# VectorE's one-hot rows as two scalar comparisons, one of them between the products, in a graph network layer

## The chip, the cores and the metric

The program runs on one core of one Trainium2 chip. The metric is the device time of one execution in microseconds (us), the median of several runs. Besides TensorE (PE; its weight loads are PEld), VectorE (DVE), ScalarE (ACT) and GpSimd (POOL), the core has SyncE (SP), which here only issues transfers.

## What is computed

A layer of a graph network over 12,500 nodes and 200,000 edges sorted by destination. Cut to what matters here:

```
h = relu(layernorm(x));  x1 = linear maps of h (64 scalars, 32 vectors of 3)   # table of 160 columns per node
weight = silu(edge_length_embedded @ W_fc1) @ W_fc2                            # 192 per edge
gs, gv = x1s[edge_src], x1v[edge_src]                                          # gather by edge
mid0a = w0 * gs * e_s                 mid0b = w3 * einsum('euc,ec->eu', gv, e_v) / sqrt(3)
mid1a = w1 * gs * e_v (3 parts)       mid1b = w2 * gv * e_s (3 parts)
agg = segment_sum(concat(mid0a, mid0b, mid1a, mid1b), edge_dst) / 4            # 384 columns per node
out = x + C_S * linear(h) + C_X * linear(linear(agg))                          # 160 columns
```

## The kernel before, in words

A prologue of some 120 us normalizes x, writes the table of x1 to HBM and works out from the destinations which windows of 128 nodes each tile of 128 edges touches. Then one loop runs over all edges. Its unit is a **pair** of two tiles (256 edges); two pairs are a **quad**, two quads the body of the loop. There are 784 pairs. The work of a pair passes through the engines:

- **POOL** (line 391) issues one indirect transfer for each tile: it reads 128 indices from SBUF (`idx`) and fetches 128 rows of the table into `G`, a ring of four pairs. It takes `g_free` ahead of each pair.
- **TensorE** maps edge lengths to hidden rows (`map_part`, line 804, once for every two quads, all at once, by `first_maps`) and hidden rows to weights (`second_map`, line 822).
- **ScalarE** scales the weights of a pair by the edge attributes into `wts` (line 461, eight activations of 96 columns; it waits for `w_ready` and `wts_free` ahead of them) and applies silu to the hidden rows (line 444).
- **VectorE** (`pair`, lines 712 to 731) waits for both gathers of the pair and for `wts_ready`. It then makes the products `dot` (line 718, 192 columns) and `prod` (line 719, 192 columns, and line 724, twice 256 columns, which the text calls the 256-column products), and the sum of `dot` over three components (line 728). This sum increments `prod_ready`. Last it makes the **one-hot rows** `hot` of the *next* pair (`make_hot`, line 709): for each of the 128 edges of a tile a row of 128 columns that is 1 where the column's number (`iota_f`) is the edge's destination in its window (`rel`). Both tiles are one tensor_tensor of 256 columns, ahead of which VectorE takes `prod_free`.
- **TensorE** multiplies `hot` by `prod` (`tile_sum`, line 893, 384 columns, once a tile), which adds the tile's edges into the sums of the current window. The first tile's product of a pair increments `prod_free`.

Where a tile enters a new window (97 times in all), VectorE makes another one-hot (`hotx`, line 680: a tensor_scalar of 128 columns with two scalars that are read from SBUF) and finishes an older window's output (lines 689 to 696); TensorE and ScalarE have work for the window as well (lines 847 to 867, 469 and 473). The further into the run, the more windows there are for each pair, since destinations are denser at low numbers.

Nothing schedules this: the order on each engine is as it is written in its block, and semaphores keep the rings apart. The tokens that matter for the change:

- `prod_free` (taken by VectorE ahead of a one-hot, three tokens at first): the one-hot that is made in pair k needs the first `tile_sum` of pair k - 2.
- `wts_free` (taken by ScalarE ahead of a pair's activations): before, given by VectorE's `make_hot`; a pair m needs that of pair m - 4.
- `len_free` (taken by SP ahead of each load of edge lengths): before, given by `tile_sum` of the second tile of pairs 0 and 1 of a body (pairs 2 and 3 give none). `first_maps` at the start of each body needs both loads.

Of the kernel before, what the change touches and what calls it, by code (L numbers as in the profile page):

```python
# [8 lines left out]
ALU = mybir.AluOpType  # L9
ACT = mybir.ActivationFunctionType  # L10
AX = mybir.AxisListType
# [3 lines left out]
P = 128  # L15
# [15 lines left out]
BT = BQ * QT  # L31
BP = BT // 2
# [19 lines left out]
def gnn_kernel(nc, x, dst_u, dst_t, src_q, attr_q, len_T, nv, wn_in, w, out):  # L52
# [7 lines left out]
    with ctx:  # L60
# [156 lines left out]
        def take(eng, s, n=1):  # L217

            eng.wait_ge(s, n).then_inc(s, -n)  # L219
# [177 lines left out]
        def _(act):  # L397
# [52 lines left out]
            act.sem_inc(wts_free, BP - 1)  # L450
# [101 lines left out]
        def _(dve):  # L552
# [155 lines left out]
            def make_hot(n, cols):  # L708
                return nc.vector.tensor_tensor(hot[:, n], iota_f[:].unsqueeze(1).to_broadcast([P, 2, P]),  # L709
                                               rel[:, cols].unsqueeze(2).to_broadcast([P, 2, P]), ALU.is_equal)  # L710

            def pair(s, h, g, round_):
                n = s * 2 + h
                for j in range(2):
                    dve.wait_ge(gathered[n * 2 + j], round_)
# [5 lines left out]
                if h:  # L721
                    op.then_inc(idx_free, 1)
                for j in range(2):
                    op = nc.vector.tensor_tensor(prod[:, n, j, :, 0:S], wts[:, n, j, :, 0:S],  # L724
                                                 G[:, n, j, 0:S].unsqueeze(1).to_broadcast([P, 4, S]), ALU.mult)
                op.then_inc(g_free, 1)
                take(dve, dot_done)
                nc.vector.tensor_reduce(prod[:, n, :, 0, S:MID], dot[:, h].rearrange("p j c u -> p j u c"),  # L728
                                        AX.X, ALU.add).then_inc(prod_ready, 1)
                take(dve, prod_free)  # L730
                make_hot((n + 1) % BP, bass.ds(g * BT + (n * 2 + 2), 2)).then_inc(wts_free, 1)
# [17 lines left out]
            def between(enter):  # L749
                nc.vector.tensor_scalar(rel[:], rel[:], -float(P), None, ALU.add)  # L750
                dve.drain()
                make_hot(0, slice(0, 2))
                entered(enter(), slice(TILES - 1, TILES), slice(NB, NB + 1))

            take(dve, prod_free)
            make_hot(0, slice(0, 2)).then_inc(wts_free, 1)
# [5 lines left out]
        def _(pe):  # L762
# [128 lines left out]
            def tile_sum(n, j, q):  # L891
                freed = {(0, 1), (1, 1)}
# [3 lines left out]
                if j == 0:  # L896
                    op.then_inc(prod_free, 1)
                elif (n, j) in freed:
                    op.then_inc(len_free, 1)
# [4 lines left out]
            def ahead(s, h):  # L904
# [6 lines left out]
                else:  # L911
                    take(pe, b_free)
                    second_map(s, 0)
# [100 lines left out]
```

## Time and profile before

| | us |
|---|---|
| median of 3 runs | 2235.45 (2234.03 to 2236.63) |
| the profiled execution, its own time | 2230.17 |
| its span | 2228.3 |
| TensorE busy | 2136.6 (96% of the span) |
| ScalarE busy | 1851.2 (83%) |
| VectorE busy | 1741.9 (78%) |
| GpSimd busy | 1598.0 (72%) |

The profiled execution takes 1.9 us more than its span, and the median is 5.3 us above the profiled execution. Busy time is the sum of the durations that the profile gives; on VectorE and ScalarE the next instruction starts some 0.08 us before the end of the one ahead of it, so the distance from start to start is what an instruction costs. POOL's busy time leaves out about 0.30 us between two gathers in which the engine waits for nothing that the profile shows ("issue").

### The profile page before, as it was taken

The numbers are of one execution on the slowest core, as the hardware profiler recorded it, in microseconds if no ns is written. First come the engines' busy times: TensorE is split into PE (matmuls) and PEld (weight loads), VectorE is DVE, ScalarE is ACT, GpSimd is POOL, SyncE is SP. The second block draws the span as 40 slices with busy tenths as digits, with TensorE's granted clock in tenths as the row PEclk, the third lists the DMA queues.
The fourth block names the chain that finished last, engine by engine and source line by source line (L and its number), as shares of the span: only waits on it lengthen the run. The fifth ranks groups of instructions, "written<-read, shape, count | busy, mean of one in ns | idle before, by whom it ended". The sixth has DMA issues, their size and how long they took to land. (4 is left out here: it accounts for less than half of the span.)

```text
span 2228.3 us, 65892 instructions
## 1 busy us (share of the span) xinstructions
PE 2136.6 (96%) x10121; PEld 1489.7 (67%) x10122; DVE 1741.9 (78%) x5505; ACT 1851.2 (83%) x7078; POOL 1598.0 (72%) x1595
## 2 busy tenths in 40 slices
PE   7979999999999999999999999999999999999998
PEld 7956666666666666666666666666666766667776
DVE  8857777777777777777778788878788888888887
ACT  5868888888888888888888888888888888888886
POOL 1057777777777777777777777777777777777764
PEclk9979999999999999999999999999999999999999
DMA  5523232232333333333333333333333333333333
GB/s 181 156 64 69 69 69 67 69 70 69 72 71 74 76 70 74 73 73 78 74 78 78 72 78 79 78 75 79 77 79 76 80 83 78 76 81 76 81 79 63
DMA packets 252917, 176.31 MB, mean 79 GB/s; under 512 B 147965, under 2 KB 223462, under 8 KB 252894
## 3 DMA queue, kind: packets, MB, share of 16 engines
q0 software_dynamic: 75792, 129.45, 23.8%
q1 hardware_dynamic: 147792, 30.28, 6.9%
q10 hardware_dynamic: 29310, 16.31, 2.6%
q8 instruction: 11, 0.18, 0.0%
q14 instruction: 12, 0.10, 0.0%
HBM read 159.80 MB, written 16.05 MB: 79 GB/s over the span
## 5 line engine op out<-in xcount | busy, mean ns | idle before, releaser
L391 POOL DMA_INDIRECT G<-x_table,idx x1568 | 1588.2, 1013 | 539.9 <-issue 390.5
L461 ACT ACTIVATE work<-bank_b,attr 128x96 f32<-128x96 f32 x6272 | 1513.2, 393 | 326.1 <-ACTq L219 313.7
L893 PE MATMUL bank_c<-work 128*128 128x384 f32 x3136 | 1183.0, 497 | 30.1 <-PEq L219 20.1
L893 PEld LDWEIGHTS bank_c<-work 128*128 128x128 f32 x3136 | 549.4, 190 | 334.2 <-issue 148.4
L822 PEld LDWEIGHTS bank_b<-wfc,hid 128*128 128x128 f32 x3148 | 548.3, 191 | 225.2 <-issue 57.7
L822 PE MATMUL bank_b<-wfc,hid 128*128 128x192 f32 x3148 | 646.3, 328 | 15.3 <-PEq L219 15.1
L724 DVE TENSOR_TENSOR work<-work,G 128x256 f32<-128x256 f32 x1568 | 592.9, 419 | 0.0
L718 DVE TENSOR_TENSOR dot<-G,work 128x192 f32<-128x192 f32 x784 | 280.7, 358 | 378.7 <-DVEq L219 331.2
L709 DVE TENSOR_TENSOR work<-iota_f,rel 128x256 f32<-128x256 f32 x785 | 327.5, 417 | 30.0 <-DVEq L219 28.8
L728 DVE TENSOR_REDUCE work<-dot 128x64 f32<-128x192 f32 x784 | 285.9, 365 | 0.0
L719 DVE TENSOR_TENSOR work<-G,work 128x192 f32<-128x192 f32 x784 | 276.0, 352 | 0.0
L444 ACT ACTIVATE hid<-bank_a 128x512 f32<-128x512 f32 x394 | 275.2, 699 | 0.0
L804 PE MATMUL bank_a<-lens,wfc 64*128 64x256 f32 (+1 forms) x1574 | 228.6, 405 | 18.3 <-PEq L219 17.0
L804 PEld LDWEIGHTS bank_a<-lens,wfc 64*128 64x128 f32 x1574 | 141.0, 187 | 73.9 <-issue 67.4
L847 PE MATMUL bank_c<-work,hotx 128*128 128x384 f32 x194 | 84.4, 517 | 1.1 <-PEq L219 1.1
L787 PE MATMUL bank_c<-wn,work 128*128 128x128 f32 (+1 forms) x588 | 78.5, 271 | 0.0
L860 PE MATMUL bank_o<-fold,aggT 96*128 96x64 f32 x588 | 77.0, 268 | 0.0
L787 PEld LDWEIGHTS bank_c<-wn,work 128*128 128x128 f32 x588 | 75.3, 196 | 0.4 <-ACT work L417 0.3
L860 PEld LDWEIGHTS bank_o<-fold,aggT 96*128 96x128 f32 x588 | 74.1, 193 | 0.0
L469 ACT COPY aggT<-bank_t 96x512 f32<-96x512 f32 x98 | 62.3, 635 | 7.4 <-ACTq L219 7.4
L867 PEld LDWEIGHTS bank_t<-ident,agg 128*96 128x96 f32 x392 | 46.5, 127 | 32.0 <-issue 19.3
L855 PEld LDWEIGHTS bank_o<-fold,aggT 96*128 96x128 f32 x196 | 32.1, 190 | 50.9 <-issue 43.1
(89 smaller groups left out, 648.1 us busy)
## 6 DMA issues: line engine op xcount, KB each, us to landing
G<-x_table,idx POOLq DMA_INDIRECT x1568
lens<-in_len_T SPq DMA_DIRECT2D x396, 20.0 KB
xin<-in_x SPq DMA_DIRECT2D x14, 560.0 KB, 5.6
x_table<-nodes SPq DMA_DIRECT2D x14, 560.0 KB, 3.3
xw<-in_x ACTq DMA_DIRECT2D x98, 80.0 KB
out<-outs ACTq DMA_DIRECT2D x97, 80.0 KB
idx<-in_src_q SPq DMA_DIRECT2D x396, 2.0 KB
attr<-in_attr_q SPq DMA_DIRECT2D x394, 8.0 KB
```

Source lines behind the costliest of these rows:

```text
L391: pool.indirect_dma_start(out=G[:, n, j, :], out_offset=None, in_=x1, in_offset=bass.IndirectOffsetOnAxis(ap=idx[:, s, h * 2 + j:h * 2 + j ...
L444: nc.scalar.activation(hid[:, s, :], bank_a[s][:], ACT.Silu).then_inc(hid_ready, 1)
L461: op = nc.scalar.activation(wts[:, r, j, c, :], bank_b[h][:, col:col + MID], ACT.Copy, scale=attr[:, s, 2 * h + j, c:c + 1])
L709: return nc.vector.tensor_tensor(hot[:, n], iota_f[:].unsqueeze(1).to_broadcast([P, 2, P]), rel[:, cols].unsqueeze(2).to_broadcast([P, 2, ...
L718: nc.vector.tensor_tensor(dot[:, h], gv, wts[:, n, :, 1:4, S:MID], ALU.mult).then_inc(dot_done, 1)
L719: op = nc.vector.tensor_tensor(prod[:, n, :, 1:4, S:MID], gv, wts[:, n, :, 0:1, S:MID].to_broadcast([P, 2, 3, V]), ALU.mult)
L724: op = nc.vector.tensor_tensor(prod[:, n, j, :, 0:S], wts[:, n, j, :, 0:S], G[:, n, j, 0:S].unsqueeze(1).to_broadcast([P, 4, S]), ALU.mult)
L728: nc.vector.tensor_reduce(prod[:, n, :, 0, S:MID], dot[:, h].rearrange("p j c u -> p j u c"), AX.X, ALU.add).then_inc(prod_ready, 1)
L787: op = nc.tensor.matmul(to[:, :, S * k:S * k + width], hT[:, b % 2, P * k:P * (k + 1)], wn[:, k, :, 0:width], start=True, stop=True, skip_ ...
L804: return nc.tensor.matmul(bank_a[s][:, a:z], wfc1[h:h + HALF, :], lens[h:h + HALF, a:z], start=True, stop=True, skip_group_check=True)
L822: op = nc.tensor.matmul(bank_b[h][:, 2 * MID * j:2 * MID * (j + 1)], hid[:, s, P * (2 * h + j):P * (2 * h + j + 1)], wfc2[:], start=True, ...
L893: op = nc.tensor.matmul(bank_c[:, bass.ds(q, 1), 0:FEAT].rearrange("p o f -> p (o f)"), hot[:, n, j, :], prod[:, n, j].rearrange("p c f -> ...
```

## The change

`make_hot` now makes one tile's rows at a time, as a tensor_scalar of 128 columns whose scalar is read from SBUF. In each pair, `prod_free` is taken and the first tile's one-hot made right behind the second 192-column product; then come the sum of `dot`, the two 256-column products, and the second tile's one-hot, which now increments `prod_ready`. `G` is given back (`g_free`) by the second 256-column product, as before. `wts_free` now comes from TensorE's `tile_sum` of the pair's second tile, and `len_free` from the first product of `second_map(s, 0)` in the middle of each quad. Initial tokens are adapted. The number of tokens per body is unchanged.

```diff
-            act.sem_inc(wts_free, BP - 1)
+            act.sem_inc(wts_free, BP)
...
-            def make_hot(n, cols):
-                return nc.vector.tensor_tensor(hot[:, n], iota_f[:].unsqueeze(1).to_broadcast([P, 2, P]),
-                                               rel[:, cols].unsqueeze(2).to_broadcast([P, 2, P]), ALU.is_equal)
+            def make_hot(n, j, col):
+                return nc.vector.tensor_scalar(hot[:, n, j, :], iota_f[:], rel[:, col], None, ALU.is_equal)
...
+                take(dve, prod_free)
+                make_hot(ahead, 0, bass.ds(g * BT + (n * 2 + 2), 1))
+                take(dve, dot_done)
+                nc.vector.tensor_reduce(prod[:, n, :, 0, S:MID], dot[:, h].rearrange("p j c u -> p j u c"),
+                                        AX.X, ALU.add)
                 for j in range(2):
                     op = nc.vector.tensor_tensor(prod[:, n, j, :, 0:S], wts[:, n, j, :, 0:S],
                                                  G[:, n, j, 0:S].unsqueeze(1).to_broadcast([P, 4, S]), ALU.mult)
                 op.then_inc(g_free, 1)
-                take(dve, dot_done)
-                nc.vector.tensor_reduce(prod[:, n, :, 0, S:MID], dot[:, h].rearrange("p j c u -> p j u c"),
-                                        AX.X, ALU.add).then_inc(prod_ready, 1)
-                take(dve, prod_free)
-                make_hot((n + 1) % BP, bass.ds(g * BT + (n * 2 + 2), 2)).then_inc(wts_free, 1)
+                make_hot(ahead, 1, bass.ds(g * BT + (n * 2 + 3), 1)).then_inc(prod_ready, 1)
...
             def tile_sum(n, j, q):
-                freed = {(0, 1), (1, 1)}
...
-                if j == 0:
-                    op.then_inc(prod_free, 1)
-                elif (n, j) in freed:
-                    op.then_inc(len_free, 1)
+                op.then_inc(wts_free if j else prod_free, 1)
...
                     take(pe, b_free)
-                    second_map(s, 0)
+                    second_map(s, 0, len_free)
```

On VectorE, in the loop over pairs, before (lines 718 to 728 are the products and the sum, line 709 the one-hot rows, with a register instruction ahead of it for the column of `rel`):

```order
L718 TENSOR_TENSOR dot<-G,work 128x192 [waits gathered1,wts_ready,gathered0]
L719 TENSOR_TENSOR work<-G,work 128x2x3x32
L724 TENSOR_TENSOR work<-work,G 128x4x64 x2
L728 TENSOR_REDUCE work<-dot 128x2x32 [waits dot_done]
L709 ISA [waits prod_free]
L709 TENSOR_TENSOR work<-iota_f,rel 128x256
L254 ISA
L254 TENSOR_LOAD row
```

The four products with two inputs from SBUF stand in a row, then the sum, then the one-hot rows. The same place now:

```order
L718 TENSOR_TENSOR dot<-G,work 128x192 [waits gathered1,wts_ready,gathered0]
L719 TENSOR_TENSOR work<-G,work 128x2x3x32
L709 ISA [waits prod_free]
L709 TENSOR_SCALAR work<-iota_f,rel 128x128
L726 TENSOR_REDUCE work<-dot 128x2x32 [waits dot_done]
L729 TENSOR_TENSOR work<-work,G 128x4x64 x2
L709 ISA
L709 TENSOR_SCALAR work<-iota_f,rel 128x128
```

The row of four products is cut in two by a one-hot and the sum, the wait for `prod_free` has moved ahead of the sum and of the 256-column products, and one instruction is two.

## Rows read from the trace of the kernel before

**Rows 1.** The page, part 1: engine, busy us, share of the span, instructions.
```profile
PE 2136.6 (96%) x10121; PEld 1489.7 (67%) x10122; DVE 1741.9 (78%) x5505; ACT 1851.2 (83%) x7078; POOL 1598.0 (72%) x1595
```

**Rows 2.** Seven eighths of the loop: stretch, us, busy us (instructions) by engine, clock, DMA share, GB/s.
```profile
129.00:391.00 262.00, 241.55 (x1005) 159.94 (x1006) 192.33 (x601) 217.57 (x861) 195.30 (x196) 0.98 0.30 67
391.00:653.00 262.00, 246.54 (x1054) 163.22 (x1053) 196.62 (x617) 216.19 (x850) 201.25 (x200) 0.99 0.30 70
653.00:915.00 262.00, 251.91 (x1115) 169.06 (x1114) 202.41 (x640) 221.37 (x869) 201.19 (x200) 1.00 0.32 73
915.00:1177.00 262.00, 254.43 (x1149) 171.91 (x1148) 205.65 (x652) 222.09 (x867) 201.34 (x200) 1.00 0.32 75
1177.00:1439.00 262.00, 258.08 (x1197) 178.18 (x1196) 210.91 (x670) 225.96 (x879) 201.36 (x200) 1.00 0.33 77
1439.00:1701.00 262.00, 258.90 (x1212) 178.86 (x1211) 210.71 (x672) 222.03 (x863) 202.22 (x197) 1.00 0.33 78
1701.00:1963.00 262.00, 260.27 (x1246) 183.34 (x1245) 214.34 (x680) 223.96 (x861) 199.73 (x195) 1.00 0.34 79
```

**Rows 3.** The gathers' line: duration ns least/median/most, first and last start.
```profile
L391 POOL DMA_INDIRECT G<-x_table,idx x1568: 940/947/1862, 119.1 to 2206.3; - x196
```

**Rows 4.** Timeline of POOL in the first eighth: start us, us, what, idle before.
```profile
303.37 0.97 POOL L391 DMA_INDIRECT G<-x_table,idx  x1 [0.30 <-issue]
304.65 0.95 POOL L391 DMA_INDIRECT G<-x_table,idx  x1 [0.30 <-issue]
305.90 1.14 POOL L391 DMA_INDIRECT G<-x_table,idx  x1 [0.30 <-issue]
...
308.59 0.95 POOL L391 DMA_INDIRECT G<-x_table,idx  x1 [0.30 <-issue]
...
311.09 1.18 POOL L391 DMA_INDIRECT G<-x_table,idx  x1 [0.30 <-issue]
```

**Rows 5.** Timeline of VectorE in the same stretch.
```profile
304.92 0.36 DVE L718 TENSOR_TENSOR dot<-G,work 128x192 f32<-128x192 f32 x1 [0.78 <-DVEq L219]
305.19 0.35 DVE L719 TENSOR_TENSOR work<-G,work 128x192 f32<-128x192 f32 x1
305.46 0.76 DVE L724 TENSOR_TENSOR work<-work,G 128x256 f32<-128x256 f32 x2
306.13 0.37 DVE L728 TENSOR_REDUCE work<-dot 128x64 f32<-128x192 f32 x1
306.41 0.42 DVE L709 TENSOR_TENSOR work<-iota_f,rel 128x256 f32<-128x256 f32 x1
307.42 0.36 DVE L718 TENSOR_TENSOR dot<-G,work 128x192 f32<-128x192 f32 x1 [0.59 <-DVEq L219]
...
311.37 0.36 DVE L728 TENSOR_REDUCE work<-dot 128x64 f32<-128x192 f32 x1
```

**Rows 6.** Groups by line and form: busy us, mean ns of one, idle before.
```profile
L696 DVE TENSOR_TENSOR outs<-parts 128x96 f32 x94 | 26.6, 283 | 0.0
L619 DVE TENSOR_SCALAR nb<-iota_f 128x98 f32<-128x98 f32 x1 | 0.2, 206 | 0.0
```

**Rows 7.** The window one-hots' line, as in rows 3.
```profile
L680 DVE TENSOR_SCALAR hotx<-iota_f,dst_i,nb x97: 332/346/574, 338.0 to 2200.7; 128x128 f32<-128x128 f32 x97
```

**Rows 8.** Timeline of VectorE: a window one-hot that takes 0.57 us.
```profile
1968.22 0.57 DVE L680 TENSOR_SCALAR hotx<-iota_f,dst_i,nb 128x128 f32<-128x128 f32 x1 [0.93 <-DVEq L219]
```

**Rows 9.** Timeline of POOL: the gather under that one-hot.
```profile
1967.80 0.95 POOL L391 DMA_INDIRECT G<-x_table,idx  x1 [0.30 <-issue]
```

**Rows 10.** Waits: who waited for whom, us in total, times, longest.
```profile
DVE work L709 <- DVEq L219: 28.8, 36, 7.4
...
ACT work L461 <- DVE work L709: 12.0, 6, 3.0
```

**Rows 11.** Timeline of TensorE in the seventh eighth, ahead of `first_maps` (line 804).
```profile
1754.04 0.81 PE L822 MATMUL bank_b<-wfc,hid 128*128 128x192 f32 x4
...
1756.72 0.49 PE L804 MATMUL bank_a<-lens,wfc 64*128 64x256 f32 x2
```

More of the change, by code:

```diff
@@ L706, in entered @@
                     dve.nop()
-            def make_hot(n, cols):
-                return nc.vector.tensor_tensor(hot[:, n], iota_f[:].unsqueeze(1).to_broadcast([P, 2, P]),
-                                               rel[:, cols].unsqueeze(2).to_broadcast([P, 2, P]), ALU.is_equal)
+            def make_hot(n, j, col):
+                return nc.vector.tensor_scalar(hot[:, n, j, :], iota_f[:], rel[:, col], None, ALU.is_equal)
             def pair(s, h, g, round_):
                 n = s * 2 + h
+                ahead = (n + 1) % BP
                 for j in range(2):
@@ L751, in between @@
                 dve.drain()
-                make_hot(0, slice(0, 2))
+                for j in range(2):
+                    make_hot(0, j, slice(j, j + 1))
                 entered(enter(), slice(TILES - 1, TILES), slice(NB, NB + 1))
             take(dve, prod_free)
-            make_hot(0, slice(0, 2)).then_inc(wts_free, 1)
+            for j in range(2):
+                make_hot(0, j, slice(j, j + 1))
             quads(dve, 0, quad, between)
```

## The prediction
> **What bounds the kernel now.** I read the busy shares first, then the same by eighths of the loop, then the timelines of the engines that could set the pace. The shares [rows 1] make it look like TensorE's kernel (96%). The eighths [rows 2] say otherwise: TensorE idles 20.5, 15.5, 10.1, 7.6 and 3.9 us of 262 in the first five and 3.1 and 1.7 in the next two, while POOL issues 200 gathers in each of the second to fifth: 1.31 us a gather, 2.62 us a pair, whatever TensorE has to do. A gather takes 0.947 us [rows 3] and the next starts 0.30 us after its end [rows 4], so undisturbed it would be 1.25 us, 2.50 a pair. POOL is the bound of the first five eighths or so, TensorE of the last three.
>
> Why 2.62 and not 2.50? The timelines, read side by side, show it [rows 4, 5]. VectorE starts a pair (line 718) 1.82 us after the end of the pair's second gather (304.65 + 0.95, then 307.42). The first gather of a later pair starts just under 1 us after such a start. That of 305.90 starts 0.98 after 304.92, in the middle of the 256-column products, takes 1.14 and ends 0.91 after the sum starts (306.13). That of 311.09 ends 0.90 after the sum at 311.37. That of 308.59 starts 1.17 after 307.42, when those products are nearly done, and takes 0.95. So a gather that begins under a product with two inputs from SBUF waits until the row of four is over at about +1.21 (0.27 + 0.27 + 0.67), and a late one is followed by an early one: the delays alternate, 0.19, 0.00, 0.23, and 0.02 at 303.37. Their mean, 0.11, is the 0.12 between 2.50 and 2.62. Undelayed, the gather would start 0.93 to 0.98 after the pair's start (0.98 less the 0.02 before it, 1.17 less 0.19).
>
> **The change, part by part.** *The one-hot rows.* Removed: one comparison of 256 columns, 0.42 us, 0.34 from start to start. Added: two of 128 columns with one scalar from SBUF, which the trace of before does not show. Below lies the tensor_scalar with no such scalar, 98 columns in 206 ns [rows 6]; above lies the window one-hot with two of them and the same 128 columns, 346 ns in the median [rows 7]. I take the middle, 0.28 us, 0.20 from start to start; the ends are 0.13 and 0.27. That the form is quick per column is seen by the tensor_tensor of 96 columns, 283 ns against 206 for 98 [rows 6]. A pair on VectorE goes from 1.83 us (0.27 + 0.27 + 0.67 + 0.28 + 0.34) to 1.89 (0.27 + 0.27 + 0.20 + 0.28 + 0.67 + 0.20), ends 1.75 and 2.03. That is +47 us of VectorE's time over 784 pairs (-63 to +157), and none of it is on the path while a pair takes 2.50 or more: the cover is VectorE's wait for the gather, 0.59 and 0.78 us ahead of line 718 [rows 5].
>
> *The order.* After it, the two 192-column products hold VectorE's second input until +0.54; the one-hot runs to +0.74, the sum to +1.02, and only then come the 256-column products, to +1.69. The gather that starts at +0.93 to +0.98 finds the sum running, which reads one input, as the one at 308.59 did, 0.05 ahead of the sum at 308.64 (1.22 after 307.42) and undelayed [rows 4]. It then is not delayed, the next starts no later, and the state holds itself: 2.50 us a pair. This is the gain: POOL's busy time above 0.947 a gather, which is 9.7, 11.9, 11.8, 11.9, 12.0, 15.7 and 15.1 us in the seven eighths [rows 2, 3]. TensorE caps it. Leaving it the 1.7 us of idle that it has where it is the bound, at most 18.8, 13.8, 8.4, 5.9, 2.2, 1.4 and 0 can go. The smaller of the two, eighth by eighth: 9.7 + 11.9 + 8.4 + 5.9 + 2.2 + 1.4 + 0 = 39.5 us. Windows (97) throw VectorE off its step for a few pairs each; for that I take off 5.5: **34 us**. What is late next is TensorE.
>
> *prod_ready* comes at 1.97 (1.69 + 0.28) instead of 1.58 after the pair's start (1.21 + 0.37). Where POOL sets the pace, a constant shift of 0.39 costs 0.39 once. Where TensorE does, VectorE is ahead and waits for it (`prod_free`, 28.8 us in 36 waits [rows 10]). That wait now stands ahead of the sum, the 256-column products and the second one-hot, 1.43 us that TensorE must not catch up. Behind the token it has a second tile, a second map and the next pair's sums, and two maps with one pair's sums alone are 2.68 us [rows 11]. Cost 0; without that margin it would be tenths in each late pair.
>
> *wts_free.* The second map of pair m stands on TensorE behind the sums of pair m - 4, and ScalarE waits for it anyway, so the new wait never ends last. Gone is a wait for VectorE, 12.0 us in 6 [rows 10]; its worth lies between 0 and 12, and I take 0. *len_free.* The token of the second load moves from the end of the first quad to the middle of the second. From there to `first_maps` are 2.68 us less some 0.4 for the first product [rows 11]. A load's landing is not shown; the nearest is the gather's 1.82 from end to use, which leaves 0.5. I take 0; a landing of 3.3 us, which the page gives for a much larger transfer, would cost 1 us in each of some 70 bodies of the last three eighths, 70 us. SP's loads of indices and attributes are queued behind it and have a quad of room.
>
> *Against the change* speaks this. A window one-hot that starts 0.42 us into a gather takes 0.57 instead of 0.35 [rows 8, 9]: it waits 0.22 for something that the gather holds, and the gather itself takes 0.95, unharmed. So form and gather exclude one another, and here only VectorE paid. In the settled state the one-hots start 0.85 and 0.75 us into a gather (a product starts 1.82 after a gather's end, the next gather 1.56 after it), past that stretch. The Trainium skill, "SBUF — State Buffer", section "Who interferes with whom", has the harsher rule: a VectorE instruction in a two-port mode and GpSimd's work exclude each other, and either one that comes second is fully blocked, descriptors of gathers included. By that rule the new form could block the very engine that bounds; what that makes is the last rival below.
>
> **Sum.** 2230.2 - 34 = 2196 for an execution like the profiled one; the median stands 5.3 above it: **2201 us**. A measurement of this kernel can tell 0.2%, 4.5 us, from no change.
>
> **Rivals.** *More.* TensorE's busy time is modelled, and its cap may be too low: all of the first five eighths' 57 us, 2178. For it: no wait of TensorE for itself is seen there. Against: its work per pair grows with the windows [rows 2]. Chance 0.08.
>
> *Nothing.* The gathers' delay only moves: VectorE has less room to catch up after each window, and 0.35 us in each of 97 would eat the 34 us. 2235, within 4.5 us of before. Chance 0.09.
>
> *Slower by the same lock.* If the one-hot's step is 0.13, the lower end, the 256-column products start at +0.95, ahead of the gather's +0.93 to +0.98. It would then wait to their boundary at about +1.3 or their end, its delays alternating around 0.18 or more instead of 0.12: 0.06 x 500 pairs = 30 us, 2265; up to 0.35, 0.23 x 500 = 115, at the worst. It decides from a step below some 0.15. Against it: the scalar load costs something. Chance 0.09.
>
> *Slower by the form.* A gather that needs what a one-hot holds waits for it, 0.20 once a pair: 2.70 instead of 2.62, 0.08 x 500 = 40 us, and 6 more where TensorE's 2.65 or so is passed: 2281. It decides from one meeting of more than 0.12 in each pair. Against it: rows 9 and the places worked out above. This is what the page's rule would make if phases fell badly. Chance 0.08.
>
> **The numbers.** My forecast (2188 to 2216) has 0.66; with *more* that is 0.74 for faster, 0.09 the same, 0.17 slower. The range takes in *more*, *nothing* and the milder part of the two slower cases: 2176 to 2250. It leaves out some 0.16.
>
> **What would show it.** Right: gathers at a median of 0.947 with few above 1.0, some 208 in each of the first three eighths, one-hots near 0.28, TensorE's idle halved there, the late eighths unchanged. Wrong: as many gathers of 1.1 to 1.2 as before (the lock), one-hots of 0.5 in the settled part (the form), a new wait ahead of line 804 (`len_free`) or ahead of `tile_sum` in the last eighths (`prod_free`).

## The result and the profile after

The changed kernel takes **2266.7 us** (median of 4 runs, 2250.9 to 2274.85) against 2234.74 of before on the same chip: ratio 1.0133, 95% interval 1.0097 to 1.0168. It is 1.3% slower, where 1.5% faster was forecast. The profiled execution, 2250.9 us with a span of 2249.0, is the fastest of the four, so its trace shows the loss at its smallest. Where an execution took over 1.5% more than the fastest of its kernel, ratios and intervals here and below leave it out. Its busy times, which answer to [rows 1]:

```profile
PE 2154.2 (96%) x10121; PEld 1482.4 (66%) x10122; DVE 1778.2 (79%) x6290; ACT 1853.8 (82%) x7078; POOL 1625.3 (72%) x1595
```

POOL issues the same 1568 gathers and is busy 27.3 us longer (1625.3 against 1598.0) in a span that is 20.7 longer. By eighths, to be held against [rows 2]:

```profile
129.00:391.00 262.00, 246.45 (x1034) 163.54 (x1034) 202.81 (x720) 223.70 (x886) 191.94 (x203) 0.98 0.30 69
391.00:653.00 262.00, 252.19 (x1089) 166.87 (x1089) 207.09 (x736) 224.04 (x883) 199.53 (x206) 1.00 0.31 72
653.00:915.00 262.00, 252.83 (x1110) 167.76 (x1106) 206.87 (x738) 220.48 (x863) 201.62 (x199) 1.00 0.32 73
...
1177.00:1439.00 262.00, 254.30 (x1160) 171.74 (x1160) 209.52 (x748) 219.93 (x849) 202.96 (x194) 1.00 0.32 75
1439.00:1701.00 262.00, 256.68 (x1184) 174.04 (x1184) 209.54 (x749) 217.84 (x841) 203.98 (x191) 1.00 0.32 76
1701.00:1963.00 262.00, 258.30 (x1214) 176.91 (x1213) 213.43 (x760) 218.20 (x838) 204.38 (x190) 1.00 0.32 76
```

The last bracket of a row counts the gathers. In the first two eighths there are 203 and 206 against 196 and 200: most of the forecast gain is there, 13 gathers or some 17 us. From the third on there are fewer than before, down to 190 against 195. What POOL spends above 0.947 us a gather (its busy time less 0.947 times the count) fell from 21.5 to 4.1 us in the first two eighths and rose from 66.5 to 98.0 in the other five. TensorE, which was to be the bound there, idles 7.7, 5.3 and 3.7 us in the last three where it idled 3.9, 3.1 and 1.7. Counted by pairs from the loop's start, this execution is 15 us ahead of before at pair 196 and at pair 294, and 17 us behind at pair 777: what it loses, it loses in the last five eighths.

The early part, VectorE and POOL side by side (start us, us, what, idle before), answers to [rows 4, 5]:

```profile
303.84 0.95 POOL L391 DMA_INDIRECT G<-x_table,idx  x1 [0.30 <-POOLq L219]
...
306.34 0.94 POOL L391 DMA_INDIRECT G<-x_table,idx  x1 [0.30 <-POOLq L219]
306.64 0.36 DVE L718 TENSOR_TENSOR dot<-G,work 128x192 f32<-128x192 f32 x1 [0.46 <-DVEq L219]
306.92 0.35 DVE L719 TENSOR_TENSOR work<-G,work 128x192 f32<-128x192 f32 x1
307.19 0.28 DVE L709 TENSOR_SCALAR work<-iota_f,rel 128x128 f32<-128x128 f32 x1
307.38 0.37 DVE L726 TENSOR_REDUCE work<-dot 128x64 f32<-128x192 f32 x1
307.59 0.95 POOL L391 DMA_INDIRECT G<-x_table,idx  x1 [0.30 <-issue]
307.66 0.75 DVE L729 TENSOR_TENSOR work<-work,G 128x256 f32<-128x256 f32 x2
```

The one-hot takes 0.28, 0.19 from start to start; the gather at 307.59 starts +0.95 after the pair, inside the sum, and takes 0.95: undelayed, as worked out. But the 256-column products start at 307.66, **0.07 us later**. VectorE started this pair 1.85 us after the end of the pair's second gather (303.84 + 0.95, the first row).

The same kernel in its fifth eighth, behind a window:

```profile
1206.11 0.76 DVE L729 TENSOR_TENSOR work<-work,G 128x256 f32<-128x256 f32 x2
1206.31 1.38 POOL L391 DMA_INDIRECT G<-x_table,idx  x1 [0.30 <-POOLq L219]
1206.78 0.28 DVE L709 TENSOR_SCALAR work<-iota_f,rel 128x128 f32<-128x128 f32 x1
1206.97 0.36 DVE L718 TENSOR_TENSOR dot<-G,work 128x192 f32<-128x192 f32 x1
...
1207.99 1.58 POOL L391 DMA_INDIRECT G<-x_table,idx  x1 [0.31 <-issue]
1207.99 0.76 DVE L729 TENSOR_TENSOR work<-work,G 128x256 f32<-128x256 f32 x2
1208.65 0.29 DVE L709 TENSOR_SCALAR work<-iota_f,rel 128x128 f32<-128x128 f32 x1
...
1210.79 0.29 DVE L709 TENSOR_SCALAR work<-iota_f,rel 128x128 f32<-128x128 f32 x1 [0.62 <-DVEq L219]
...
1211.27 0.75 DVE L729 TENSOR_TENSOR work<-work,G 128x256 f32<-128x256 f32 x2
1211.29 1.21 POOL L391 DMA_INDIRECT G<-x_table,idx  x1 [0.30 <-issue]
```

VectorE has fallen behind and runs its pairs without a pause. The gathers at 1206.31 and 1207.99 take 1.38 and 1.58, 0.43 and 0.63 more than undisturbed: they wait until both products are over (1206.78, 1208.65). That of 1211.29, asked for just behind the start of a product too, gets in after one of them (1.21). And 1210.79 shows the new wait for `prod_free`, with the sum and the products behind it. All such waits together:

```profile
DVE work L709 <- DVEq L219: 65.7, 72, 7.4
```

against 28.8 us in 36 [rows 10]. Counting the rows of all 1568 gathers, 134 take 1.4 us or more, where there were 59; those of 0.975 to 1.23 us went from 474 to 246. The many short delays are gone, and fewer long ones cost more: 132.3 us above 0.947 in all (sum over the gathers that are longer), 104.9 before.

The edge stands out when all requests are held against the start of the 256-column products that follow or hold them. Of the 306 gathers that start 0.15 to 0.02 us ahead of it, none takes 0.01 us more than undisturbed; of the 57 that start up to 0.10 us behind it, 54 are delayed, and their mean delay is 0.42 us.

### The profile page after: what moved, and what is told of

Same layout as the page of the kernel before. It is cut to its first block and busy times, and to the rows that moved or that the text cites. A ratio compares the mean times of both kernels' runs of the same rounds, so it can differ in the third digit from the quotient of the medians.

```text
span 2249.0 us, 67461 instructions
## 1 busy us (share of the span) xinstructions
PE 2154.2 (96%) x10121; PEld 1482.4 (66%) x10122; DVE 1778.2 (79%) x6290; ACT 1853.8 (82%) x7078; POOL 1625.3 (72%) x1595
## 5 line engine op out<-in xcount | busy, mean ns | idle before, releaser
L391 POOL DMA_INDIRECT G<-x_table,idx x1568 | 1615.4, 1030 | 535.0 <-issue 366.0
L709 DVE TENSOR_SCALAR work<-iota_f,rel 128x128 f32<-128x128 f32 x1570 | 449.2, 286 | 66.1 <-DVEq L219 65.7
```

Of the source, the lines that this page charges most:

```text
L391: pool.indirect_dma_start(out=G[:, n, j, :], out_offset=None, in_=x1, in_offset=bass.IndirectOffsetOnAxis(ap=idx[:, s, h * 2 + j:h * 2 + j ...
L709: return nc.vector.tensor_scalar(hot[:, n, j, :], iota_f[:], rel[:, col], None, ALU.is_equal)
```

## The experiments

In each, ratio and interval are against the kernel before on the same chip, whose medians were 2231.6 to 2233.0. The changed kernel itself differed between chips, as shown below, so versions of it are best compared by their ratios, and with runs of one chip.

### The parts alone

The theories at the start were **A**, gathers shut out where VectorE runs pairs back to back, and **B**, the early wait for `prod_free`. First the tokens alone: `wts_free` and `len_free` moved as in the change, VectorE's order and the one-hots as before.

```diff
-            act.sem_inc(wts_free, BP - 1)
+            act.sem_inc(wts_free, BP)
...
-                make_hot((n + 1) % BP, bass.ds(g * BT + (n * 2 + 2), 2)).then_inc(wts_free, 1)
+                make_hot((n + 1) % BP, bass.ds(g * BT + (n * 2 + 2), 2))
...
-                    op.then_inc(prod_free, 1)
-                elif (n, j) in freed:
-                    op.then_inc(len_free, 1)
+                op.then_inc(wts_free if j else prod_free, 1)
...
-                    second_map(s, 0)
+                    second_map(s, 0, len_free)
```

> The kernel before with the three tokens moved as in the change (wts_free from the second tile's sum, len_free from the second map) and nothing else. Theory A (gathers shut out for 0.5 us and more by the new row of VectorE's instructions): 2230 to 2240, the gathers' time above 0.947 as before, 105 us. Rival C (the tokens make ScalarE or TensorE wait): 2250 or more, with a new wait ahead of the activations or of the map of edge lengths.

Measured 2239.62 us, ratio 1.0035 (1.0023 to 1.0047): 8 us slower.

Then the form alone: two scalar comparisons in place of the long one, at its place at the pair's end, tokens as before.

```diff
-                make_hot((n + 1) % BP, bass.ds(g * BT + (n * 2 + 2), 2)).then_inc(wts_free, 1)
+                make_hot((n + 1) % BP, 0, bass.ds(g * BT + (n * 2 + 2), 1))
+                make_hot((n + 1) % BP, 1, bass.ds(g * BT + (n * 2 + 3), 1)).then_inc(wts_free, 1)
```

> The kernel before with the one-hot rows as two tensor_scalars at the old place, behind the sum. Theory A, if the new form itself joins the row that shuts a gather out: delays of over 0.28 us in more than 150 gathers and 2250 to 2290. Theory A, if only the order does it: the old delays, 2230 to 2245. Rival B (the early wait for prod_free costs it): 2230 to 2245, since the wait stands late here.

2238.76 us, 1.0031 (1.0019 to 1.0043): 7 us slower, with 115.8 us above 0.947 in all gathers against 104.9. If the two costs add, they make 15 of the 32 us, and the rest is left to the order; that they add is not shown.

B was tried by loosening the wait: in the changed kernel `prod_free` comes with the second tile's sum but with one token more, so that the one-hot made in pair k needs the sums of pair k - 3 alone, and `wts_free` comes with the first tile's sum:

```diff
-                op.then_inc(wts_free if j else prod_free, 1)
+                op.then_inc(prod_free if j else wts_free, 1)
...
-            dve.sem_inc(prod_free, BP - 1)
+            dve.sem_inc(prod_free, BP)
```

> The changed kernel with prod_free given by the second tile's sum and one token more at the start (wts_free by the first tile's sum), so that a one-hot of pair k waits for the sums of pair k - 3 and not for the first of pair k - 2. Theory A: VectorE's wait ahead of the one-hot goes from 66 us to under 30, and the time stays at 2255 to 2275. Rival B: 2200 to 2240.

The wait was all but gone (8.8 us in 3 waits against 65.7 in 72) and nothing was gained: 2277.76 us, ratio 1.021 (1.0189 to 1.0231), with 136 gathers of 1.4 us and more. B as the whole cause falls. Whether it is slower than the changed kernel can't be said, given what that one's further runs showed (below).

### The order, the form, and the changed kernel again

The next expectations set two theories against one another: **O**, that the order makes the loss, since a gather asked for while VectorE runs pairs back to back is shut out for several of its instructions, and **F**, that the scalar form does. These four versions ran on one chip, on which the changed kernel, measured later, took 2252.17 us (1.0096). First the changed kernel with its one-hots as tensor_tensors of 128 columns:

```diff
-                return nc.vector.tensor_scalar(hot[:, n, j, :], iota_f[:], rel[:, col], None, ALU.is_equal)
+                return nc.vector.tensor_tensor(hot[:, n, j, :], iota_f[:], rel[:, col].to_broadcast([P, P]),
+                                               ALU.is_equal)
```

> The changed kernel with its order and tokens, only the one-hot rows as two tensor_tensors of 128 columns instead of two scalar comparisons (about 0.33 us each, 0.25 from start to start by the 96-column one, so VectorE's pair is 0.1 longer). Theory O (the order: gathers that are asked for while VectorE runs pairs back to back are shut out for a whole row of its instructions, whichever form the one-hot has): as slow as the changed kernel or slower, 2260 to 2285 us, with over 120 gathers of 1.4 us and more. Theory F (the form: the scalar comparison holds the gathers): the long delays behind the second one-hot go, fewer than 80 gathers of 1.4 us and more, and the time falls to 2230 to 2250.

2243.01 us, 1.0059 (1.0039 to 1.0079), with 97 gathers of 1.4 us and more: between the two expectations. The forms turned out equally long: 0.284 us for this one and 0.281 for the scalar one, 0.20 from start to start in both, so the products stand where they stood (+1.03 against +1.02). The interval overlaps that of the changed kernel on this chip (1.0058 to 1.0134), and most of the long delays are there without the scalar form. It is not what makes the order slow; whether it adds some us is not decided.

One long comparison between the 192-column and the 256-column products, so that five two-input instructions stand in a row, with the moved tokens:

```diff
+                take(dve, prod_free)
+                make_hot((n + 1) % BP, bass.ds(g * BT + (n * 2 + 2), 2))
                 for j in range(2):
                     op = nc.vector.tensor_tensor(prod[:, n, j, :, 0:S], wts[:, n, j, :, 0:S],
...
-                take(dve, prod_free)
-                make_hot((n + 1) % BP, bass.ds(g * BT + (n * 2 + 2), 2))
```

> The kernel with only the tokens moved (2239.6), and the one comparison of 256 columns put between the 192-column and the 256-column products, the sum last. All five instructions with two inputs from SBUF then stand in a row of 1.55 us. If a gather is shut out until such a row ends (theory O): the gather asked for at +0.93 to +0.98 waits some 0.6, or the pair settles later; POOL's excess over 0.947 a gather is above 150 us in all and the time 2260 to 2310 us. If the length of the row does not matter (the rival: delays end at the boundary of one instruction): 2235 to 2250, excess about 105 us as now.

2248.62 us, 1.0076 (1.0055 to 1.0096), with 195, 201 and 201 gathers in the first three eighths, where before had 196, 200 and 200, and 115.6 us above 0.947 in all. That fits the expected time of the rival (2235 to 2250): the length of the row alone does not set the delay, since a gather can get in between two of its instructions. The 9 us beyond the moved tokens need not come from the row, as the wait for `prod_free` also stands early here:

```profile
DVE work L709 <- DVEq L219: 128.2, 96, 7.4
```

Only the sum ahead of the 256-column products, both one-hots last:

```diff
-                take(dve, prod_free)
-                make_hot(ahead, 0, bass.ds(g * BT + (n * 2 + 2), 1))
                 take(dve, dot_done)
...
                 op.then_inc(g_free, 1)
+                take(dve, prod_free)
+                make_hot(ahead, 0, bass.ds(g * BT + (n * 2 + 2), 1))
                 make_hot(ahead, 1, bass.ds(g * BT + (n * 2 + 3), 1)).then_inc(prod_ready, 1)
```

> The changed kernel with both one-hots at the pair's end (with the wait for prod_free ahead of them), so that only the sum stands ahead of the 256-column products, which then run from +0.82 to +1.49. Theory O: the gather asked for at +0.93 to +0.98 falls into them and waits up to 0.5, as in the late part of the changed kernel but from the first pair on: pair period above 2.62 early, excess 120 us or more, 2260 to 2300 us. Theory F: the time is that of the kernel with the form alone (2239) or a little better, since the one-hots stand where they stood there: 2230 to 2245.

2249.37 us, 1.0076 (1.0057 to 1.0095), 195, 201 and 199 gathers in the first three eighths: the early gain is gone, as the products now lie where the requests fall. The size was expected too high, and what it loses against before is not the gathers' delay: only 20 take 1.4 us or more, and they spend 98.0 us above 0.947 in all, less than before's 104.9. The loss stands in the late eighths, where TensorE waits longer ahead of its sums (20.1 us in 55 waits before):

```profile
PE bank_c L895 <- PEq L219: 40.4, 74, 1.0
```

`prod_ready` comes with the last one-hot here, and the tokens are the moved ones; what part each has in it is not shown.

The sum *between* the two products:

```diff
-                nc.vector.tensor_reduce(prod[:, n, :, 0, S:MID], dot[:, h].rearrange("p j c u -> p j u c"),
-                                        AX.X, ALU.add)
                 for j in range(2):
+                    if j:
+                        nc.vector.tensor_reduce(prod[:, n, :, 0, S:MID], dot[:, h].rearrange("p j c u -> p j u c"),
+                                                AX.X, ALU.add)
                     op = nc.vector.tensor_tensor(prod[:, n, j, :, 0:S], wts[:, n, j, :, 0:S],
```

> The changed kernel with the sum between the two 256-column products instead of ahead of both. No two of the long products follow one another, so by theory O a gather asked for in the first of them gets in at the sum (delay 0.1 to 0.35 instead of 0.5 to 0.64): fewer than 80 gathers of 1.4 us and more, excess below 110 us, 2235 to 2255 us; but the gather asked for at +0.93 to +0.98 now meets the first product (+0.74 to +1.07), so the early pairs pay 0.05 to 0.1, 2.53 to 2.58 us a pair. Theory F: the products' place is nothing to it, 2260 to 2275.

2236.87 us, 1.0021 (1.001 to 1.0031), 50 gathers of 1.4 us and more, 100.1 us above 0.947 in all: as theory O said. Moving one instruction of 0.37 us takes back some 15 of the 19 us that the changed kernel loses on this chip.

The changed kernel was then run again, beside a version of it with the tokens as before (`wts_free` from VectorE's first one-hot, `len_free` from the second tile's sum), one of the split version with the same tokens, and `len_free` alone moved in the kernel before:

```diff
+                make_hot(ahead, 0, bass.ds(g * BT + (n * 2 + 2), 1)).then_inc(wts_free, 1)
...
+                if j == 0:
+                    op.then_inc(prod_free, 1)
+                elif n < 2:
+                    op.then_inc(len_free, 1)
```

> The changed kernel once more, to set its time beside the next three on one chip and to see how far its executions differ: 2251 to 2275 us. Theory O expects that its slow executions have more gathers of 1.4 us and more than the profiled one had (134), since one shut-out gather decides where the next one meets VectorE.

> The changed kernel with the tokens as they were: len_free again from the second tile's sum of pairs 0 and 1 of a body, wts_free from VectorE's first one-hot. If the tokens cost here what they cost alone (2239.6 against 2231.6, in the last three eighths), this runs 6 to 10 us below the changed kernel of the same call, 2245 to 2262 us. If they are innocent here (the order alone makes the loss, TensorE's waits are only a consequence of late gathers): within 3 us of it.

> The sum between the two 256-column products (2236.9 with the moved tokens) and the tokens as they were, as in the run beside it. If early gain and late loss are separate things: 2237 less the 8 us of the tokens, 2226 to 2232 us, and below the kernel before by up to 0.3%; the last three eighths go back to 2.70, 2.73, 2.73 us a pair. If the late loss belongs to the order or the form: 2233 to 2240.

> The kernel before with len_free alone moved to the second map of the second quad. If this token makes the loss of the two (+8 us), by a wait for edge lengths ahead of line 804: 2237 to 2241 us with more waits there than before (15 us in all). If wts_free makes it: 2230 to 2234.

The surprise was the changed kernel itself: 2294.61 us (2271.74 to 2313.24), ratio 1.0245 (1.021 to 1.0279). Its executions differ by 2% while before's stay within 0.6%; the granted clock, 0.992, is that of the others. With the tokens of before it took 2285.78 (2272.66 to 2294.2), ratio 1.0242: no difference that can be told inside this spread. The split version with those tokens took 2223.2, ratio 0.9963 (0.995 to 0.9976), the first that beats both. `len_free` alone made 2238.61, 1.0036 (1.0024 to 1.0049): 7 us, nearly the whole loss of the two tokens.

This is the first eighth and the second of the slowest execution, 2313.24 us:

```profile
129.00:391.00 262.00, 234.10 (x961) 152.75 (x960) 188.17 (x665) 207.96 (x821) 196.62 (x188) 0.97 0.26 64
391.00:653.00 262.00, 236.83 (x1001) 153.68 (x1002) 191.96 (x679) 208.76 (x820) 203.88 (x191) 1.00 0.27 66
```

188 and 191 gathers, where the first trace of the same program had 203 and 206. The version with the tokens of before, profiled at 2284.77 us, lies between them:

```profile
129.00:391.00 262.00, 236.47 (x986) 154.42 (x987) 194.37 (x687) 213.05 (x845) 195.60 (x191) 0.99 0.27 66
391.00:653.00 262.00, 244.88 (x1048) 160.60 (x1047) 201.95 (x715) 216.15 (x850) 201.08 (x201) 1.00 0.29 70
```

The slowest execution's timeline at the place that was shown above:

```profile
303.05 0.95 POOL L391 DMA_INDIRECT G<-x_table,idx  x1 [0.30 <-issue]
303.27 0.36 DVE L718 TENSOR_TENSOR dot<-G,work 128x192 f32<-128x192 f32 x1 [0.47 <-DVEq L219]
...
304.02 0.36 DVE L726 TENSOR_REDUCE work<-dot 128x64 f32<-128x192 f32 x1
304.30 0.75 DVE L729 TENSOR_TENSOR work<-work,G 128x256 f32<-128x256 f32 x2
304.31 1.56 POOL L391 DMA_INDIRECT G<-x_table,idx  x1 [0.30 <-issue]
304.97 0.28 DVE L709 TENSOR_SCALAR work<-iota_f,rel 128x128 f32<-128x128 f32 x1
305.87 0.36 DVE L718 TENSOR_TENSOR dot<-G,work 128x192 f32<-128x192 f32 x1 [0.62 <-DVEq L219]
...
306.18 1.14 POOL L391 DMA_INDIRECT G<-x_table,idx  x1 [0.30 <-POOLq L219]
...
307.62 1.04 POOL L391 DMA_INDIRECT G<-x_table,idx  x1 [0.30 <-issue]
...
309.08 0.36 DVE L718 TENSOR_TENSOR dot<-G,work 128x192 f32<-128x192 f32 x1 [1.24 <-DVEq L219]
```

The gather at 304.31 starts +1.04 after its pair, 0.01 us behind the start of the products instead of 0.07 ahead of it, and takes 1.56. It throws the next two off as well, which meet line 719 and the second one-hot (1.14 and 1.04), and the pairs are 2.60 and 3.21 us apart. So the program can settle on **two sides of the edge**: of the first gathers of the first 196 pairs, taken where they start 0.7 to 1.7 us after a pair, 17 of 178 lie past +1.00 in the first trace and 136 of 164 here. The gathers of the second came home earlier: the median from the end of the instruction to the last token of its transfer, taken from all 784 pairs, is 1.576 us here and 1.572 in the run beside it with other tokens, against 1.612 in the first trace. VectorE starts on that arrival, so an early arrival makes POOL's next request late by VectorE's clock. That the arrival picks the side is argued, not shown: the version with the loosened wait had 1.620, the latest of these, and took 2277.76 us.

### The edge, and what the wait and the one-hot's place cost

Theory **E** says that the early loss hangs on the distance from the requests to the start of the 256-column products. To move that edge, both one-hots went ahead of the sum, so that the products start at +1.22; `prod_ready` comes with the second product, and `g_free` with the next pair's first one-hot:

```diff
                 take(dve, prod_free)
-                make_hot(ahead, 0, bass.ds(g * BT + (n * 2 + 2), 1))
+                make_hot(ahead, 0, bass.ds(g * BT + (n * 2 + 2), 1)).then_inc(g_free, 1)
+                make_hot(ahead, 1, bass.ds(g * BT + (n * 2 + 3), 1))
...
-                op.then_inc(g_free, 1)
-                make_hot(ahead, 1, bass.ds(g * BT + (n * 2 + 3), 1)).then_inc(prod_ready, 1)
+                op.then_inc(prod_ready, 1)
```

> The changed kernel with both one-hots ahead of the sum, so that the 256-column products start at +1.22 instead of +1.03 and the gathers' phase (+0.88 to +0.98) lies 0.25 from that edge instead of 0.05 to 0.15 (prod_ready on the second product; g_free moves to the next pair's first one-hot, since an instruction gives one token). Theory E (the edge: the changed kernel's early pairs have two states, 2.50 us where the gather is asked for ahead of +1.03, 2.73 where it is asked for behind it and shut out for two products): only the first state is left early, 2.50 to 2.54 us a pair in each of the first three stretches of 98 pairs whatever the chip's landing time, fewer than 60 gathers of 1.4 us and more in the first half of the run, 2225 to 2250 us, and some 45 us below the changed kernel of the same call. Rival (the order as such, VectorE that runs ahead): as the changed kernel, within 15 us.

> The changed kernel on the chip of these three. It was 2251 to 2275 us in one call and 2272 to 2313 in another, whose executions had gathers that landed 0.036 us earlier (1.576 against 1.612 after the end of the instruction). Theory E: a landing nearer 1.61 goes with early pairs near 2.54 and a time near 2260, one nearer 1.58 with 2.65 to 2.75 and 2280 and more.

2230.91 us, 0.9992 (0.9979 to 1.0005), with 201, 206 and 203 gathers early, beside 2252.17 (1.0096, 1.0058 to 1.0134; 201, 204 and 201) for the changed kernel on this chip, where the median arrival was 1.612. So the changed kernel is 21 us slower than with its edge moved, even where its gathers arrive late, and in these traces its time goes with the arrival as expected. A difference of some 45 us was expected; by pair 294 the difference is 8 us, so that most of it arises later, and the earlier `prod_ready` may have a part in it. That the moved edge holds with an early arrival was not seen: this chip had 1.616.

The last two steps. In one version the split order with the tokens of before got `prod_ready` on the second product and `g_free` on the one-hot behind it. In the other both one-hots and the wait also went to the pair's end (the diff is against the split order with these tokens):

```diff
                 if h:
                     op.then_inc(idx_free, 1)
-                take(dve, prod_free)
-                make_hot(ahead, 0, bass.ds(g * BT + (n * 2 + 2), 1)).then_inc(wts_free, 1)
                 take(dve, dot_done)
...
-                op.then_inc(g_free, 1)
-                make_hot(ahead, 1, bass.ds(g * BT + (n * 2 + 3), 1)).then_inc(prod_ready, 1)
+                op.then_inc(prod_ready, 1)
+                take(dve, prod_free)
+                make_hot(ahead, 0, bass.ds(g * BT + (n * 2 + 2), 1)).then_inc(wts_free, 1)
+                make_hot(ahead, 1, bass.ds(g * BT + (n * 2 + 3), 1)).then_inc(g_free, 1)
```

> The best kernel so far (2223 us: sum between the 256-column products, tokens as before) with prod_ready on the second product and g_free on the one-hot behind it, in exchange. If TensorE's late part waits for prod_ready, which comes 0.2 to 0.28 earlier now: the last three stretches fall by 0.02 to 0.05 us a pair, 2208 to 2220. If it does not: 2221 to 2226.

> The sum between the two 256-column products, which start right behind the 192-column ones, and both one-hots behind them with the wait for prod_free at the pair's end; prod_ready on the second product (+1.5), wts_free and g_free on the one-hots, len_free as before. The sum then runs from +0.88 to +1.15, and the gathers' phase lies inside it with 0.17 to 0.28 ahead of the next two-input product. Theory E: 2.50 to 2.54 us a pair early, and the late eighths at those of before or better (2.67, 2.72, 2.73), since prod_ready is earlier and the wait late: 2200 to 2218 us. Rival (two scalar comparisons in a row ahead of the next pair's products cost what they did with both at the end): 2225 to 2240.

The earlier `prod_ready` showed no gain (2229.8, 0.9988, 0.9977 to 0.9999, beside 0.9963 without it on the other chip). The other is the best kernel of the study: **2192.0 us, ratio 0.9827** (0.9799 to 0.9854). Its first, second, fifth and seventh eighth, and its timeline:

```profile
129.00:391.00 262.00, 247.44 (x1033) 163.47 (x1033) 204.37 (x715) 222.62 (x884) 192.83 (x202) 0.97 0.30 69
391.00:653.00 262.00, 254.26 (x1104) 169.63 (x1104) 213.06 (x748) 227.43 (x895) 198.37 (x209) 1.00 0.32 73
...
1177.00:1439.00 262.00, 260.00 (x1214) 181.25 (x1213) 222.68 (x784) 228.68 (x890) 199.93 (x204) 1.00 0.34 79
...
1701.00:1963.00 262.00, 260.03 (x1245) 183.09 (x1245) 220.20 (x776) 223.18 (x858) 191.07 (x194) 1.00 0.34 79
```

```profile
307.95 0.36 DVE L718 TENSOR_TENSOR dot<-G,work 128x192 f32<-128x192 f32 x1 [0.42 <-DVEq L219]
308.23 0.35 DVE L719 TENSOR_TENSOR work<-G,work 128x192 f32<-128x192 f32 x1
308.50 0.42 DVE L728 TENSOR_TENSOR work<-work,G 128x256 f32<-128x256 f32 x1
308.83 0.37 DVE L726 TENSOR_REDUCE work<-dot 128x64 f32<-128x192 f32 x1
308.97 0.95 POOL L391 DMA_INDIRECT G<-x_table,idx  x1 [0.30 <-issue]
309.11 0.42 DVE L728 TENSOR_TENSOR work<-work,G 128x256 f32<-128x256 f32 x1
309.44 0.51 DVE L709 TENSOR_SCALAR work<-iota_f,rel 128x128 f32<-128x128 f32 x2
```

The sum runs from +0.88 to +1.16, and the gather asked for at +1.02 finds it. POOL spends 2.0 us above 0.947 a gather in the first two eighths and 26.4 in the other five, no gather takes more than 1.25 here, and TensorE idles 2.0 us of 262 from the fifth on: now it is the bound.

Three more took this version apart: it again on another chip, the wait for `prod_free` alone moved ahead of the 256-column products (the diff is against this version), and the same order with the long comparison (with the moved tokens for `wts_free` and `len_free`, `g_free` on the comparison).

```diff
                     op.then_inc(idx_free, 1)
+                take(dve, prod_free)
...
                 op.then_inc(prod_ready, 1)
-                take(dve, prod_free)
```

> The version with the sum between the 256-column products and both one-hots last, once more on another chip: if it has one state (theory E), 2188 to 2198 us again, unlike the changed kernel, which moved by 40 us between calls; gathers' time above 0.947 each 35 to 50 us in all.

> The same with the wait for prod_free alone moved ahead of the 256-column products, where the changed kernel has it; the one-hots stay last. The version with wait and first one-hot there took 2229.8 us, this one without either 2192.0. If the wait makes the 38 us (VectorE stands with work that TensorE wants behind it): 2215 to 2230, waits ahead of the one-hots or products of 60 us and more against 25. If the one-hot's place makes them (a longer row of two-input instructions, requests shut out): 2190 to 2200.

> The same order of products and sum with the one-hot rows as before, one tensor_tensor of 256 columns (prod_free ahead of it), and the changed kernel's tokens for wts_free and len_free, which cost 8 us alone. If only the place of the sum matters: 2195 to 2206 us. If the two scalar comparisons have a part of their own in the gain (a request inside them waits under 0.1, inside the long comparison up to 0.34): 2208 to 2225.

Again 2193.61 us, 0.9821 (0.98 to 0.9843). Its median arrival was 1.601, so that this version was not seen with one as early as 1.576 either. The early wait made 2205.35, 0.9881 (0.9858 to 0.9904), some 12 us; it now stands ahead of the products, and the profile's waits show it:

```profile
DVE work L729 <- DVEq L219: 104.1, 99, 6.4
```

The first one-hot's place makes the other 24 us of the 38 between the two versions (2205.35 to 2229.8, on two chips, between which this kernel differed by 1.6). The old form in the new order took 2202.01, 0.9866 (0.9842 to 0.9891), 8 us more. Its moved tokens cost 8 us alone, in the old order; if they cost as much here, the scalar form itself is worth nothing, but no run separates the two.

## Why the prediction was wrong

**What bounds, and why 2.62 us** was right. The best version lowers POOL's time above 0.947 from 88.0 us (21.5 + 66.5) to 28.4 in the seven eighths and the run by 41 us.

**The one-hot's size** was right: 281 ns in the median, 0.19 to 0.20 from start to start, where 0.28 and 0.20 were forecast. The remark beside it, that the form is quick per column, was wrong: the tensor_tensor of the same 128 columns took 284 ns. The number was the middle of two bounds, so that it hit is in part luck.

**The step that failed is "the next starts no later, and the state holds itself".** The working had the request at +0.93 to +0.98 (its own terms give +0.96 to +0.98) and the products at +1.02, saw that nothing pushes the request back, and stopped. It did not ask how far the next two-input row is and how much the request wanders. It wanders by a tenth: it came at +0.95 and at +1.04 in two executions of one program. In the profiled execution of 2250.9 us the state held early on, for 15 us; in that of 2313.24 it did not, and pair 196 started 24 us later than before. The price of being 0.01 late is 0.61 us, and the delayed gather spoils the next. The rival "slower by the same lock" had the mechanism and, at 2265, nearly the time, but its condition was wrong: it was tied to a step below 0.15, as if only the lower side of +0.98 mattered, and got 0.09. The time is luck: it was added up from short delays in the early pairs, and the fastest trace lost late.

**"Windows throw VectorE off its step ... I take off 5.5"** was the second miss, and in the fastest execution the larger one. In the last five eighths POOL's time above 0.947 did not fall, it rose by 31.5 us (66.5 to 98.0). While VectorE catches up after a window its phase runs through all places, and what counts is no longer where the settled request lies but what it meets on average. Of the 160 requests that came between 0.02 us ahead of the first 256-column product and the second one's start 129 were delayed, 71 of them past both; of 212 into a one-hot, 139, and 77 of these by over 0.4 us. These 77 lie in the second one-hot with the next pair right behind it, and wait some 0.63 us each, 48 of the 132.3 us.

**`prod_free` at 0** was mis-sized: the early wait is worth 12 us in the best order. The margin of 1.43 against 2.68 us was taken for two pairs in step and does not hold behind windows: there are 72 waits instead of 36, and in the loop all but a few stand three or four pairs behind a window's one-hot.

**`wts_free` and `len_free` at 0:** `len_free` costs 7 us in the kernel before, `wts_free` nothing that can be told beside it. The estimate left 0.5 us of room and called it enough. Where the 7 us go is open: TensorE's waits ahead of line 804 barely changed (18.4 us in 44, 17.0 in 46 before), only VectorE's ahead of the one-hot grew (41.2 us in 53 against 28.8 in 36). Inside the changed kernel the tokens' part could not be told from its spread.

**The rival from the skill.** The Trainium skill, "SBUF — State Buffer", section "Who interferes with whom", says that a VectorE instruction with two SBUF inputs contends with a GpSimd instruction that reads SBUF, and of the shared port pair that whoever issues first holds it for the whole instruction. The traces agree on the exclusion (in the changed kernel delays of up to 0.63 us on 0.947) and go beyond the Trainium skill in one thing: the wait often does not end with that instruction, but behind the next one or further (71 of 129). The part of that rule on two-port forms, on which the last rival rested, was not what slowed the kernel: with tensor_tensors in their place 11 us of loss stayed, where the changed kernel lost 19 on that chip, and the two intervals overlap. VectorE did pay for the scalar form, off the path: in the best version the 463 one-hots that start 0.50 to 0.70 us into an undelayed gather take 0.46 down to 0.33 us, while tensor_tensors in the same stretch (385 in the old form in that order) take what they take elsewhere, 0.42.

## What to carry to other kernels

Where an engine's requests settle a tenth of a microsecond from a stretch in which they are shut out, the gain of that phase is not there to be counted: work out the distance to the next edge on both sides and the price on the far one, and put the harmless instruction (here the one-input sum) around the place where requests fall, not just ahead of the bad row. Here, breaking one row of long two-input products in two was worth more than the form of an instruction. When one program's executions spread by 2% and its neighbour's by 0.6%, suspect two ways of settling before comparing medians, and look at the same stretch in a fast and a slow trace.

## What the hardware showed that was not expected

A gather that is shut out does not always get in at the end of the instruction that held it: 0.63 us at 1207.99 is past two products of 0.34 each, 0.26 at 1211.29 past one, with requests that fall within 0.02 us of the product's start in both. A gather asked for in the second one-hot with the next pair right behind it waited 0.63 us in 77 of 92 cases in the changed kernel, and 0.09 in all 21 in the best version. What decides which is open. The time for a gather's data to arrive differed between executions by 0.04 us in the median (1.572 to 1.616), and the executions with early arrivals of the changed kernel took 20 to 40 us more. Letting VectorE run further ahead (one token more) took its wait away and gave no time back: 136 gathers of 1.4 us and more where there had been 134.
